# Set-up of a fused attention, state-space and feed-forward kernel: head 0's keys loaded in quarters, feed-forward weights prepared during the first sequence

### Which function is being tuned?

```
x = x + xattn(layernorm(x), ctx)      # 16 heads of 16, 4096 keys; Q = x Wq, K, V = ctx Wkv, O = softmax(QK/4) V, O Wo
x = x + mamba(layernorm(x))           # in_proj, convolution, selective scan over 16 states, out_proj
x = x + ffn(layernorm(x))             # three bit-linear layers

def weight_quant(w):                  # for w_gate, w_up, w_down (256 x 1024 values each)
    scale = 1.0 / clip(mean(abs(w)), EPS)
    return clip(round(w * scale), -1, 1) / scale
```

### Which lines change?

Head 0's stacked keys are loaded in four quarters of two chunks while later chunks are projected, and head 0's first pass (now ordered by quarters) runs between the projections; the six units of head 1 that the set-up ran move into the first three steps of the loop. Heads 1 and 2, `wo_s` and the raw feed-forward weights are loaded behind that. The weights lie in buffers that the mixer uses from sequence 1 on, are summed by VectorE in halves during heads 2 to 4 and made ternary by GpSimd during heads 6 to 11. The memset of ones in `kp` moves from the end of the set-up to its start. ScalarE, VectorE and TensorE begin behind four of the weight loads instead of eleven.

```diff
 def _timetable(b):
+    if b == 0:
+        for k in range(3):
+            for i in range(2):
+                job(2 + k, 2 + 3 * i, "weight_sum", k, i)
+                job(6 + 2 * k + i, 2, "weight_scaled", k, i)
+                job(6 + 2 * k + i, 4, "weight_clipped", k, i)
+                job(6 + 2 * k + i, 6, "weight_ternary", k, i)
+        bank(5, 2, "weights")
...
+QUARTERS_AT = {4: (0,), 6: (1,), 8: (2,), 10: (3,)}
 for _i in range(len(K_FIRST)):
-    USES_FIRST += [("K", _i)] + ([("V", _i)] if _i < NC else []) + ([("weights",)] if _i == 3 else [])
-USES_FIRST += [("max", 0)]
+    USES_FIRST += [("K", _i)] + ([("V", _i)] if _i < NC else [])
+    USES_FIRST += [("quarter", _q) for _q in QUARTERS_AT.get(_i, ())]
+HEAD0 = [(_t, _c) for _q in range(4) for _c in (2 * _q, 2 * _q + 1) for _t in range(QT)]
+BANKS_FIRST = [_u for _u in USES_FIRST if _u[0] != "quarter"] + [("max", 0)]
...
+def units_at(T):
+    if T < LEAD // 2:
+        first = UNITS + 4 * T
+        return range(first, first + 2), range(first + 2, first + 4)
+    U = UNITS + LEAD + 2 * T
+    return (range(U, U + 1), range(U + 1, U + 2)) if U < B * NH * UNITS else ((), ())
+
+def tile_of(U):
+    return HEAD0[U] if U < UNITS else (U % UNITS // NC, U % NC)
...
-        raw = [kp[:, i, :].bitcast(F32) for i in range(3)]
+        raw = ((wbuf[:, 0:FI], wbuf[:, FI:2 * FI]), (flat(zs), flat(xc)), (flat(delta), flat(hs2)))
+        ones_f = flat(u_s)[:, 512:512 + P]
...
 # SyncE, set-up
-            load_ctx(0, "K", 0)
-            load_ctx(0, "V", 1)
-            for i, src in enumerate((wgT, wuT, wdT)):
-                sp.dma_start(raw[i], src).then_inc(s_raw, 16)
+            def load_first(cs, s_part):
+                cols = slice(cs[0] * 512, (cs[-1] + 1) * 512)
+                for i in range(len(PARTS_K)):
+                    sp.dma_start(kp[i * DH:(i + 1) * DH, 0, cols], kpart[0:DH, PARTS_K[i], 0, cols]).then_inc(s_part, 16)
+
             for i in range(len(K_FIRST)):
                 full_wait(sp, SETUP, ("V" if i < NC else "K", i))
                 if i + 2 < len(K_FIRST):
                     load_ctx(0, "KV"[i % 2], K_FIRST[i + 2][1])
+                if i in (3, 5, 7):
+                    q = (i - 3) // 2
+                    sp.wait_ge(s_klo, 2 * q + 2)
+                    if q == 0:
+                        sp.wait_ge(s_q, QT)
+                        for j in range(len(PARTS_K)):
+                            sp.dma_start(qp[j * DH:(j + 1) * DH, 0, :], qpart[0:DH, PARTS_Q[j], 0, :]).then_inc(s_first[0], 16)
+                    load_first((2 * q, 2 * q + 1), s_first[q])
+                if i in (8, 9):
+                    sp.wait_ge(s_klo, i - 1)
+                    load_first((i - 2,), s_slot[0])
             load_ctx(0, "V", v_unit(0)[1])
             load_ctx(0, "K", k_unit(0)[1])
+            for h in range(1, RING - 1):
+                load_head(h)
             for h in range(NH):
                 r = (h % HG) * DH
                 sp.dma_start(wo_s[r:r + DH, h // HG, :],
                              woR[h:h + 1, 0:DH, 0:D].rearrange("a p d -> (a p) d")).then_inc(s_wo, 16)
-            sp.wait_ge(s_klo, NC)
-            sp.wait_ge(s_q, QT)
-            sp.wait_ge(s_tern, 1)
-            for h in range(RING - 1):
-                load_head(h)
+            for k, src in enumerate((wgT, wuT, wdT)):
+                for i in range(2):
+                    sp.dma_start(raw[k][i], src[:, i * FI:(i + 1) * FI]).then_inc(s_raw, 16)
...
 # TensorE
-            pe.wait_ge(s_w, 16 * NWEIGHTS)
-            pe.wait_ge(s_cst, 1)
-            for use in USES_FIRST[:-1]:
-                fill(SETUP, use)
-            for U in range(UNITS):
-                pass1(U)
-            fill(SETUP, ("max", 0))
-            for U in range(UNITS, UNITS + LEAD):
-                pass1(U)
-            pe.wait_ge(s_cst, 2)
+            pe.wait_ge(s_w0, 16 * NFIRST)
+            for use in USES_FIRST:
+                if use[0] == "quarter":
+                    for U in range(4 * use[1], 4 * use[1] + 4):
+                        pass1(U)
+                else:
+                    fill(SETUP, use)
+            fill(SETUP, ("max", 0))
...
 # ScalarE
-            act.wait_ge(s_w, 16 * NWEIGHTS)
-            f(a_s[:, :, :], a_s[:, :, :], ACT.Exp).then_inc(s_alog, 1)
             work(SETUP, ("norm_ln", "att"))
-            for use in USES_FIRST:
+            for use in BANKS_FIRST[:-1]:
                 work(SETUP, use)
+            act.wait_ge(s_w, 16 * NWEIGHTS)
+            f(a_s[:, :, :], a_s[:, :, :], ACT.Exp).then_inc(s_alog, 1)
+            work(SETUP, ("max", 0))
...
 # GpSimd
+                if kind in ("weight_scaled", "weight_clipped", "weight_ternary"):
+                    k, i = what[1:]
+                    part, at = raw[k][i], 3 * (2 * k + i)
+                    if kind == "weight_scaled":
+                        pool.wait_ge(s_wq, 1)
+                        g.tensor_scalar(part, part, winv[:, k:k + 1], ROUND, ALU.mult, ALU.add).then_inc(s_wp, 1)
+                    if kind == "weight_clipped":
+                        pool.wait_ge(s_wp, at + 1)
+                        g.tensor_scalar(part, part, ROUND - 1.0, ROUND + 1.0, ALU.max, ALU.min).then_inc(s_wp, 1)
+                    if kind == "weight_ternary":
+                        pool.wait_ge(s_wp, at + 2)
+                        last = g.tensor_scalar(flat((wg_q, wu_q, wd_q)[k])[:, i * FI:(i + 1) * FI], part, -ROUND, None,
+                                               ALU.add).then_inc(s_wp, 1)
...
             g.memset(zero[:, :, :], 0.0)
-            g.memset(ones_f[:, :], 1.0).then_inc(s_cst, 1)
+            g.memset(ones_f, 1.0).then_inc(s_cst, 1)
+            pool.wait_ge(s_cst, 1)
+            g.memset(kp[96:128, :, :], 1.0).then_inc(s_cst, 1)
+            pool.wait_ge(s_cst, 2)
             for i in range(len(K_FIRST)):
                 work(SETUP, ("K_mid", i))
-            pool.wait_ge(s_tern, 1)
-            pool.wait_ge(s_klo, len(K_FIRST))
-            g.memset(kp[96:128, :, :], 1.0).then_inc(s_cst, 1)
...
 # VectorE
+                if kind == "weight_sum":
+                    k, i = what[1:]
+                    if (k, i) == (0, 0):
+                        dve.wait_ge(s_raw, 16 * 6)
+                    last = v.tensor_reduce(wsum[:, i, k:k + 1], raw[k][i], AX_X, ALU.add, apply_absolute_value=True)
+                    if (k, i) == (2, 1):
+                        last.then_inc(s_tot, 1)
+                if kind == "weights":
+                    full_wait(dve, b, what)
+                    v.tensor_scalar(wmean[:, :], ps_x[:, 0:3], 1.0 / (FI * D), EPS, ALU.mult, ALU.max).then_inc(x_free, 1)
+                    ...
             v.tensor_copy(id_b[:, :], id_f[:, :])
+            for t in range(QT):
+                work(SETUP, ("q_parts", t))
+            for use in USES_FIRST:
+                if use[0] == "K":
+                    work(SETUP, ("K_sub", use[1]))
+                    work(SETUP, ("K_mid", use[1]))
+                if use[0] == "quarter":
+                    for U in range(4 * use[1], 4 * use[1] + 4):
+                        reduce_unit(U)
...
-                if i < 3:
-                    if i == 0:
-                        dve.wait_ge(s_raw, 16 * 3)
-                    last = v.tensor_reduce(wsum[:, i:i + 1], raw[i], AX_X, ALU.add, apply_absolute_value=True)
-                ...
-                if 5 <= i < 8:
-                    k, w = i - 5, (wg_q, wu_q, wd_q)[i - 5]
-                    link(v.tensor_scalar(raw[k], raw[k], winv[:, k:k + 1], ROUND, ALU.mult, ALU.add))
-                    link(v.tensor_scalar(raw[k], raw[k], ROUND - 1.0, ROUND + 1.0, ALU.max, ALU.min))
-                    last = v.tensor_scalar(flat(w), raw[k], -ROUND, None, ALU.add)
-            for U in range(UNITS + LEAD):
-                reduce_unit(U)
```

More of the change, by code:

```diff
@@ L65 @@
 ROUND = 1.5 * 2.0 ** 23
-NWEIGHTS = 11
+NFIRST, NWEIGHTS = 4, 7
 LOADS = 2 * len(PARTS_K) * 16
@@ L218 @@
         LAST += [_w for _w in beside(B - 1, _h, _s) if _w[0] in MIXER + MIXER_JOBS or "mix" in _w or "ffn" in _w or "out" in _w]
+def units_at(T):
[6 more added lines that the diff above has]
+    return HEAD0[U] if U < UNITS else (U % UNITS // NC, U % NC)
 def has_sums(head):
     return head > 0 and (head - 1) % NH > 0
-ALL_BANKS = [(SETUP, 0, _u) for _u in USES_FIRST]
+ALL_BANKS = [(SETUP, 0, _u) for _u in BANKS_FIRST]
 for _b in range(B):
@@ L284, in build @@
         wd_q = sb("wd_q", [P, FT, D], BF16)
-        wsum = sb("wsum", [P, 3])
+        wsum = sb("wsum", [P, 2, 3])
         wmean = sb("wmean", [P, 3])
@@ L317, in build @@
         oT = sb("oT", [P, 2, NQ])
-        ones_f = oT[:, 0, 0:P]
         mx = sb("mx", [P, 2, QT, NC])
@@ L375, in build @@
         bcd = nc.dram_tensor("bc_scratch", [2 * NS, NQ], F32, kind="Internal").ap()
+        s_w0 = sem("first_weights_loaded")
         s_w = sem("weights_loaded")
+        s_first = [sem(f"quarter{q}_of_first_head_loaded") for q in range(3)]
```

(92 more changed lines are left out.)

### What did one profiled run look like?

How to read it: one execution, slowest core, us unless ns; L and a number is a source line. 1 busy time by engine, 2 the same in 40 slices (tenths; PEclk the granted TensorE clock), 3 DMA queues, 4 the chain that set the end, 5 groups by cost and what they waited for, 6 DMA issues and landing times.

```text
span 1398.1 us, 23665 instructions
## 1 busy us (share of the span) xinstructions
PE 1171.0 (84%) x8757; PEld 548.8 (39%) x8770; DVE 1067.1 (76%) x1822; ACT 947.0 (68%) x1970; POOL 561.4 (40%) x292
## 2 busy tenths in 40 slices
PE   4399999999898989989898988989889998863563
PEld 3134444444444434434443433444433333332121
DVE  5677788777569988686568989776669998833975
ACT  3247777777868878566868877675878885645422
POOL 1521000211239989110218997310329995000640
PEclk9679999999999999888989999998999999986896
DMA  5466565455345546244345544444444553010210
GB/s 179 92 100 95 90 102 102 80 98 126 52 92 102 119 97 114 48 71 111 54 80 97 114 101 105 68 75 93 68 72 89 100 94 56 1 40 16 64 42 8
DMA packets 67284, 115.57 MB, mean 83 GB/s; under 512 B 17953, under 2 KB 44449, under 8 KB 60129
## 3 DMA queue, kind: packets, MB, share of 16 engines
q1 hardware_dynamic: 67168, 114.06, 43.0%
HBM read 59.33 MB, written 1.18 MB: 43 GB/s over the span
## 4 chain that ended last, share of the span: by engine, by line
PE 47%; DVE 26%; ACT 9%; POOL 6%; issue 6%; DMA 4%; SPq 2%; DVEq 0%; POOLq 0%; ACTq 0%
PE ps_s L621 11%; PE ps_o L633 11%; PE ps_m L609 9%; DVE mx L1071 9%; DVE wbuf L1241 4%; PE misc L653 3%; ACT prob L809 3%; DMA bc<-bc_scratch 3%; PE misc L661 2%; DVE hs L1241 2%; POOL xbuf L971 2%; PE misc L708 2%; POOL xc L1034 1%; PE misc L729 1%; PE misc L675 1%
## 5 line engine op out<-in xcount | busy, mean ns | idle before, releaser
L1071 DVE TENSOR_REDUCE mx<-ps_m 128x1 f32<-128x512 f32 x1024 | 662.1, 681 | 215.0 <-PE ps_m L609 211.0
L809 ACT ACTIVATE prob<-ps_s 128x512 f32<-128x512 f32 x1024 | 579.7, 598 | 261.2 <-PE ps_s L621 257.0
L609 PE MATMUL ps_m<-kp,qp 96*128 96x512 bf16 x1024 | 406.0, 398 | 41.2 <-DVE mx L1071 20.3
L621 PE MATMUL ps_s<-qp,kp 98*128 98x256 bf16 x2048 | 407.5, 281 | 38.8 <-ACT prob L809 36.1
L633 PE MATMUL ps_o<-prob,v_all 128*17 128x256 f32 x4096 | 329.3, 394 | 0.1
L621 PEld LDWEIGHTS ps_s<-qp,kp 98*128 98x128 bf16 x2048 | 155.7, 100 | 358.9 <-ACT prob L809 247.0
L997 POOL TENSOR_TENSOR kpart<-krest,kpart 128x512 bf16<-128x512 f32 x59 | 69.7, 1181 | 249.4 <-ACT kpart L841 217.9
L990 POOL TENSOR_TENSOR krest<-krest,kpart 128x512 f32<-128x512 f32 x28 | 32.4, 1158 | 294.8 <-ACT kpart L832 294.8
L609 PEld LDWEIGHTS ps_m<-kp,qp 96*128 96x128 bf16 x1024 | 101.7, 99 | 90.5 <-DVE mx L1071 53.3
L633 PEld LDWEIGHTS ps_o<-prob,v_all 128*17 128x17 f32 x4096 | 68.3, 96 | 165.8 <-issue 142.5
L971 POOL TENSOR_TENSOR xbuf<-u_s,bc 128x1024 f32<-128x1024 f32 x32 | 78.7, 2460 | 135.6 <-DVE u_s L1215 109.9
(11 more groups left out here) (170 smaller groups left out, 1169.3 us busy)
## 6 DMA issues: line engine op xcount, KB each, us to landing
kp<-kpart SPq DMA_DIRECT2D x384, 128.0 KB, 3.3
ctx_c<-in_ctxT SPq DMA_DIRECT2D x120, 256.0 KB, 3.3
bc<-bc_scratch SPq DMA_DIRECT2D x128, 128.0 KB, 3.5
qp<-qpart SPq DMA_DIRECT2D x384, 8.0 KB, 3.2
wbuf<-in_winT SPq DMA_DIRECT2D x4, 1024.0 KB, 7.0
x_next<-in_x SPq DMA_DIRECT2D x8, 256.0 KB, 3.2
kp<-in_wgT SPq DMA_DIRECT2D x1, 1024.0 KB, 6.7
kp<-in_wuT SPq DMA_DIRECT2D x1, 1024.0 KB, 8.7
```

Source lines behind the costliest of these rows:

```text
L609: mm(ps_m[:, U % 3, :], qp[0:SROWS, slot, t * P:(t + 1) * P], kp[0:SROWS, slot, c * 512:(c + 1) * 512], start=True, stop=True).then_inc(s_ ...
L621: last = mm(ps_s[:, i % 2, j * NQ:(j + 1) * NQ], kp[0:MROWS, slot, k * P:(k + 1) * P], qp[0:MROWS, slot, :], start=True, stop=True)
L809: f(prob[:, T % 2, half * 512:(half + 1) * 512], ps_s[:, i % 2, :], ACT.Exp).then_inc(s_exp, 1)
L1071: v.tensor_reduce(mx[:, head % 2, u // NC, u % NC:u % NC + 1], ps_m[:, U % 3, :], AX_X, ALU.max).then_inc(s_red, 1)
```

### What were the times without the change?

| | |
|---|---|
| time, median of 3 runs | 1400.09 us (1396.19 to 1402.8) |
| profiled execution: time, span | 1399.94 us, 1398.1 us |
| busy share of the span: PE, DVE, ACT, POOL | 84%, 76%, 68%, 40% |
| chain that ended last: PE, DVE, ACT, DMA and issue queue | 47%, 26%, 9%, 6% |
| 0 to 20 us: PE, DVE busy | 7.15, 7.38 us |
| 40 to 64 us: PE, DVE busy | 6.21, 19.65 us |
| 64 to 88 us: PE, DVE busy, granted TensorE clock | 16.68, 15.13 us, 0.50 |
| 110 to 160 us (sequence 0): PE, DVE, ACT busy | 49.33, 37.98, 38.84 us |
| first pass-2 product starts | 83.64 us |
| DVE sum of magnitudes of one weight, 128x2048 | 2.28 us, three times |
| issues of heads 0 to 2 on SyncE | from 58.65 to 82.2 us, 36 of them, 0.65 us each |
| loads of the three weights (1 MB each) land | 16.0, 18.4, 20.9 us |
| a step of sequence 0 without extra work | 1.54 us, of it 1.29 us of DVE reductions |

### Faster or slower?

The edit cost 0.86% of the run time.

The change made the kernel 0.9% slower: 1413.19 us median (1404.08 to 1417.32) against 1401.18 us (1391.22 to 1407.89); ratio 1.0086, 95% interval 1.0055 to 1.0116.

A forecast was written before the change was run, and what follows sets the result against it. The prediction took set-up and sequence 0 as the bound, with loads one behind another on SyncE. Plus 3 to plus 6 us if the memset blocks (6 in 10), minus 5 to 0 if not, gave 1403 us, range 1394 to 1409.

The forecast's parts named there:

- the context's wait behind the weights: Set-up's end: head 1's context, issued behind 3 MB of weights draining at about 2.45 us a MB.
- The forecast of a gain without the block: If the memset holds nobody: head 1's key projection at 93 to 97 us, 3 to 7 us gained, time 1395 us.
- The lower clock behind the wait: TensorE behind the wait for head 1's context: the prediction has no term for its clock.
- The step by which the memset, if it blocks, holds VectorE until about 15 us: Set-up: xn 4 us later, head 1's key projection at 102 to 105 us, 2 to 5 us lost; chance 6 in 10.
- Without the block: Set-up, memset not holding VectorE: xn near 6 us, SyncE's loop starting at 86 to 89 us.
- The weight work in sequence 0: Six sums of about 1.15 us and the scale chain, in steps with 0.25 us VectorE slack: 1 to 3 us more.
- the three score banks: Sequence 0: they were to absorb most of the weight sums and scale chain, leaving 1 to 3 us.
- The prediction's sum: Whole kernel: about plus 3 to plus 6 us if the memset blocks, minus 5 to 0 if not.

### Why was the prediction wrong?

The main cause of the slower time is that the change puts two waits on the chain of the set-up and head 0, each worth 9 to 10 us, against a gain of about 8 us from the rest of it. One is VectorE held by the memset that now stands at the start. The other is the context for head 1's keys, issued behind the six loads of feed-forward weights (3 MB). The end of sequence 0 shows it (ScalarE's copy of its last head's sums). With only the memset moved behind the key work, this copy came at 327.45 us; with only the weight loads moved to the idle stretch of the set-up, at 327.65 us; with both, at 317.43 us; with the change as it was, at 336.78 us; in the kernel before, at 325.20 us. So the memset costs 9.3 to 10.2 us, the place of the weight loads 9.1 to 10.0 us, and the rest of the change gains 7.8 us. 9.3 + 10.0 - 7.8 = 11.5 us, and the medians differ by 12.0 us (1413.19 against 1401.18).

- The step that failed most is the price of the context's wait behind the weights. The prediction named this wait, but counted 7 to 8 us for it, 3 MB at 2.45 us a MB, which is the distance between the landings of the weights in the kernel before. The context landed 10.32 us after its issue, and 11.18 us after it with the memset moved. A row of the kernel before had shown a wait of this size: its third weight landed 10.69 us after its issue, with two contexts and two weights issued in the 2 us ahead of it. After the change the copies of head 3's stacked keys, issued right behind the context, went through the same queue, which moved 332 GB/s at a DMA share of 1.03 between 98 and 108 us; how much of the extra wait is theirs no run shows. So head 1's key projection started at 108.34 us and not at 102 to 105, and with the memset taken away it was at 99.77 us and not at 93 to 97. The forecast of a gain without the block falls with it: that kernel took 1404.63 us and not 1395.
- The lower clock behind the wait was put at nothing. After 8.6 us without work the granted clock was 0.50, and the projection's two products took 2.08 us instead of 1.02 us. With the weight loads in the idle stretch TensorE did not stand there, and the clock stayed at 1.00. That moved the projection forward by 6.2 us, and the time from it to the end of head 1 became 2.9 us shorter. So of the 9.1 us that this run won back, about a third was the lower clock.
- The step by which the memset, if it blocks, holds VectorE until about 15 us was right in kind, and it had the better odds. A tiny instruction on two values per partition ran from 4.47 to 14.78 us, the memset from 1.01 to 14.76 us. With the memset moved, the same instruction took 0.17 us. The memset only writes, and that did not spare VectorE. The Trainium skill, page "SBUF — State Buffer", section "Who interferes with whom", says that a VectorE `tensor_scalar` in its two-port mode and a GpSimd instruction take a shared pair of ports for a whole instruction, and the second to come waits. The trace agrees: the two ends lie 0.02 us apart. No run shows in which mode the instruction ran.
- Its size was short. The prediction held back xn alone; in fact the variance, several steps ahead of it, was held, and ScalarE's logarithm and exponential still had to follow (from 14.81 us). So xn came at 16.07 us, not 15, and the first key product at 22.28 us instead of 17.11 before: 5.2 us later, not 4.
- Without the block, xn was to come near 6 us and SyncE's issues were to reach the loop at 86 to 89 us. Both were right: with the memset moved they were 6.09 us and 88.55 us, and with the change as it was SyncE reached the loop at 97.98 us, behind a block of 10.3 us.
- The weight work in sequence 0 was priced at 1 to 3 us and cost 0.3. The six sums took 1.21 us each on VectorE, and the heads that hold them ended as far behind the kernel before as the heads ahead of them, to 0.02 us. The prediction gave that slack to the three score banks, which no run tests.
- The prediction's sum does not follow from its terms: 2 to 5 us lost and 1 to 3 us more make 3 to 8 us, and it wrote 3 to 6. The measured 12 us lie above both.
- That the 3 MB were the cause, and not SyncE's order of issue, needed a second placement to show. With the loads spread over heads 0 and 1, head 0 ended 9.8 us sooner than with the change as it was, but head 1 gave 8.4 us of that back: the last of head 3's copies took 7.38 us to land, TensorE stood 4.08 us for it, and the clock behind that was 0.50 again. With the loads in the idle stretch nothing was given back.

### What carries over to other kernels?

Before work is moved to the start of a kernel, ask what each moved instruction will run beside. In the old place of this memset 16 reductions of VectorE ran at 0.60 us each; in its new place it held one scaling instruction for 10 us. Here the 3 MB of loads belonged where the queue was idle, not where the issuing engine had nothing else to do: the 256 KB issued behind them landed 1.3 us after the last of them, 10.3 us after its own issue. A wait of TensorE costs more than its length where the clock behind it is the lower one (about 2.9 us more here). When a change holds a gain and two losses, the end of each head in the trace tells them apart better than the medians do: the median of the kernel before alone was 1399.41 us in one set of runs and 1401.89 us in another.

### What did the runs show of the hardware?

The length of a held VectorE instruction shows nothing of its work: 128x2 values took 10.31 us beside a GpSimd memset and 0.17 us without it. Not every instruction is held: the statistics of 128x256 values took 0.75 us for two, beside the memset and with it moved. GpSimd's three steps on half a weight differ much; the timeline after the change has them on the same tile, 128x1024:

```profile
178.75 1.12 POOL L1046 TENSOR_SCALAR wbuf<-wbuf,winv 128x1024 f32<-128x1024 f32 x1
...
193.42 3.63 POOL L1049 TENSOR_SCALAR wbuf<-wbuf 128x1024 f32<-128x1024 f32 x1
197.13 2.78 POOL L1052 TENSOR_SCALAR wg_q<-wbuf 128x1024 bf16<-128x1024 f32 x1
```

Multiply and add took 1.12 us, maximum and minimum 3.63 us, and the addition into bfloat16 2.78 us. The profile's spans on GpSimd are rough, and no run here tells why they differ.
